# A hybrid scan, attention and expert kernel: image 1's attention with queries on partitions and probabilities turned by transposing DMA transfers

## The chip, the cores and the metric

The kernel runs on one core of one Trainium2 chip. Its time is the device time of one launch in microseconds (us), the median of several runs. The core has five engines that run their own instruction queues and wait for each other through semaphores: TensorE (PE: matmuls into PSUM, weight loads are shown apart as PEld), VectorE (DVE), ScalarE (ACT), GpSimd (POOL) and SyncE (SP, which here only issues DMA transfers). PSUM has eight banks of 512 f32 columns per partition.

## The reference, cut to what matters

```python
# --- layer 0 ---
x = x + conv_ref(group_norm(x), ...)          # a state-space scan in two directions
# --- layer 1 ---
t = to_tokens(x)                              # 2 images, 2304 tokens, 128 channels
t = t + attn_ref(layer_norm(t), w_qkv, w_out, b_out)
t = t + ffn_ref(layer_norm(t), router_w, router_b, expert_w, expert_b)

def attn_ref(x, w_qkv, w_out, b_out):         # 8 heads of 128 channels
    q, k, v = split_heads(x @ w_qkv)
    scores = einsum('bhid,bhjd->bhij', q, k) * 128 ** -0.5
    A = softmax(scores, axis=-1)
    z = einsum('bhij,bhjd->bhid', A, v)
    return merge_heads(z) @ w_out + b_out
```

The change lies in `attn_ref` for the second of the two images (image 1).

## The kernel before, in words

Phases follow each other with a barrier between them: `weight_phase` (the weights of q and k are multiplied into one matrix per head, those of v and the output into another), `stem_phase`, `scan_phase` (image 0's scan), `attention_phase` for image 0 (which also carries image 1's scan on VectorE, ScalarE and GpSimd), `attention_phase` for image 1 (which also carries image 0's router) and `expert_phase`. All engines' instruction orders are written out by hand in loops.

One attention phase has 8 heads times 6 column groups of W = 384 queries: NF = 48 turns, numbered T (or F). There are 2304 keys, in NT = 18 tiles of 128. An f32 operand is held as two f16 parts, `hi` and `lo`, and each product is three matmuls (hi·hi, hi·lo, lo·hi). One turn T before:

- `project` makes the 384 query columns (three matmuls), `take_q` on ScalarE and `low_q` on VectorE split them into `q_hi`, `q_lo`. It runs LEAD = 3 turns ahead.
- The scores are computed with the keys on partitions, `scores(T, kt)`: three matmuls of 384 columns for each of the 18 key tiles (lines 888 to 890). The exponential must have the maximum of each query subtracted, and a query is a column here, so it cannot be a bias of ScalarE. For this the kernel computes the hi·hi product a second time with the queries on partitions, `maxima(M, kt)` (line 904), reduces it on VectorE (`part_max`, line 1257; `whole_max`, lines 1263 and 1265), turns the negated maxima into a row with three matmuls (`max_row`, line 854) and copies it into partition 0 of `q_hi` (`take_row`, line 1064), whose key rows hold ones. So the maxima of a turn are computed about one turn early, and every matmul of the scores subtracts them.
- ScalarE computes each exponential twice out of PSUM: rounded to f16 (`p_hi`, line 1139) and in f32 (`p32`, line 1140); GpSimd subtracts one from the other over two key tiles at once (`p_lo`, line 1371).
- The probabilities have the keys on partitions, as the second product needs it: `weighted_sum` (lines 940 to 942) takes them straight from SBUF, three matmuls of 384 columns per key tile, LAG = 3 pairs of key tiles later.
- `output` multiplies by the output weights (line 873, f32; a column of ones in `vo` gives the sum of the probabilities), and `add_output` on VectorE divides and adds.

A turn thus has 18 × 7 matmuls of 384 columns. Two score banks, two maximum banks and two banks for the weighted sum are used in turn. In image 1's phase SP issues no DMA transfer.

## Time and profile before

| what | value |
|---|---|
| median of 3 runs | 3008.01 us (3004.4 to 3012.58) |
| the profiled execution's own time | 3011.4 us |
| its span (first to last instruction) | 3009.6 us |
| mean granted TensorE clock | 0.972 |
| busy share of the span | PE 92%, ACT 81%, POOL 77%, DVE 76% |
| image 1's attention phase | 1824.8 to 2928.2 us |

Matmuls overlap in the records (each of 384 columns is shown with 327 ns, and the next starts 0.16 us later), so the step from start to start tells what one costs. The records of ScalarE and VectorE overlap in the same way by about 0.1 us. A releaser in brackets is what ended an idle stretch.

### The profile page before, as it was taken

How to read it: one execution, taken by the hardware profiler on the slowest of the kernel's cores; microseconds unless marked ns; L12 is line 12 of the kernel's file. 1: busy time of each engine (PE TensorE's matmuls, PEld its weight loads, DVE VectorE, ACT ScalarE, POOL GpSimd, SP SyncE). 2: the span in 40 equal slices, each digit the busy share in tenths (PEclk: the TensorE clock that was granted, in tenths of full speed). 3: DMA queues.
4: the chain of work that ended last, by engine and by line, in shares of the span. 5: the costliest groups of instructions: out<-in, count | busy, mean ns of one | idle time of the engine just before them, and what ended most of it. 6: DMA issues, size and time to landing. Idle time of an engine off the chain costs nothing. (4 is left out here: it accounts for less than half of the span.)

```text
span 3009.6 us, 50112 instructions
## 1 busy us (share of the span) xinstructions
PE 2763.3 (92%) x16000; PEld 1521.8 (51%) x16000; DVE 2301.1 (76%) x4305; ACT 2423.8 (81%) x5127; POOL 2326.2 (77%) x1789
## 2 busy tenths in 40 slices
PE   4488777779999999999999998999999999999999
PEld 2122222345555555555555554666666666666654
DVE  6599999969999999999998986665555555555536
ACT  4355445459999999999999995888998989999886
POOL 1399999859999999999999994666666666666667
PEclk8699999979999999999999997999999999999999
DMA  2466666435555555555555540000000000000000
GB/s 81 125 165 158 158 164 160 132 97 130 133 131 129 135 128 137 128 136 128 135 128 133 131 116 1 1 1 1 1 1 1 1 1 1 1 1 1 1 1 32
DMA packets 67258, 244.07 MB, mean 81 GB/s; under 512 B 12338, under 2 KB 23602, under 8 KB 66483
## 3 DMA queue, kind: packets, MB, share of 16 engines
q1 hardware_dynamic: 66994, 240.87, 31.9%
q8 instruction: 127, 2.08, 0.3%
q14 instruction: 137, 1.11, 0.1%
HBM read 234.93 MB, written 5.90 MB: 80 GB/s over the span
## 5 line engine op out<-in xcount | busy, mean ns | idle before, releaser
L1371 POOL TENSOR_TENSOR p_lo<-p,p_hi 128x768 f16<-128x768 f32 x864 | 1421.6, 1645 | 450.8 <-ACT p L1140 450.6
L1257 DVE TENSOR_REDUCE max_parts<-max_ps 128x1 f32<-128x384 f32 x1728 | 941.8, 551 | 535.7 <-PE max_ps L904 508.3
L1139 ACT ACTIVATE p_hi<-s_ps,escale 128x384 f16<-128x384 f32 x1728 | 1017.8, 589 | 170.8 <-PE s_ps L890 111.6
L1140 ACT ACTIVATE p<-s_ps,escale 128x384 f32<-128x384 f32 x1728 | 1012.0, 586 | 0.0
L904 PE MATMUL max_ps<-xT_hi,q_hi 128*128 128x384 f16 x1728 | 569.6, 331 | 26.8 <-DVE max_parts L1257 20.4
L888 PE MATMUL s_ps<-q_hi,xT_hi 128*128 128x384 f16 x1728 | 566.1, 328 | 1.9 <-ACT p L1140 1.7
L940 PE MATMUL pv_ps<-p_hi,tok_hi 128*128 128x384 f16 x1728 | 563.9, 326 | 3.0 <-POOL p_lo L1371 0.7
L890 PE MATMUL s_ps<-q_hi,xT_lo 128*128 128x384 f16 x1728 | 564.3, 327 | 0.0
L889 PE MATMUL s_ps<-q_lo,xT_hi 128*128 128x384 f16 x1728 | 564.3, 327 | 0.0
L942 PE MATMUL pv_ps<-p_hi,tok_lo 128*128 128x384 f16 x1728 | 563.3, 326 | 0.0
L941 PE MATMUL pv_ps<-p_lo,tok_hi 128*128 128x384 f16 x1728 | 563.3, 326 | 0.0
L1353 POOL TENSOR_TENSOR ch<-h,xt 128x384 f32<-128x384 f32 x384 | 385.5, 1004 | 5.2 <-issue 5.1
L588 POOL TENSOR_TENSOR ch<-h,c_sb 128x512 f32<-128x512 f32 (+1 forms) x320 | 362.6, 1164 | 7.1 <-DVE h L562 6.9
L1166 DVE TENSOR_TENSOR_SCAN h<-da,state,dbx 128x384 f32<-128x384 f32 x320 | 321.1, 1003 | 5.8 <-ACT da L1040 3.8
L462 PE MATMUL delta_ps<-delta,pick 128*128 128x512 f32 (+1 forms) x640 | 296.2, 595 | 2.8 <-ACT da L521 2.3
L904 PEld LDWEIGHTS max_ps<-xT_hi,q_hi 128*128 128x128 f16 x1728 | 169.6, 98 | 180.1 <-DVE max_parts L1257 54.6
L521 ACT ACTIVATE da<-delta_ps,aneg 128x512 f32<-128x512 f32 (+1 forms) x240 | 154.2, 645 | 124.1 <-PE delta_ps L462 113.0
L888 PEld LDWEIGHTS s_ps<-q_hi,xT_hi 128*128 128x128 f16 x1728 | 169.5, 98 | 153.7 <-ACT p L1140 57.9
L1040 ACT ACTIVATE da<-rows,aneg 128x384 f32<-128x384 f32 x384 | 245.2, 639 | 0.0
L940 PEld LDWEIGHTS pv_ps<-p_hi,tok_hi 128*128 128x128 f16 x1728 | 169.0, 98 | 124.8 <-ACT z L1120 20.4
L890 PEld LDWEIGHTS s_ps<-q_hi,xT_lo 128*128 128x128 f16 x1728 | 169.3, 98 | 112.5 <-issue 1.0
L942 PEld LDWEIGHTS pv_ps<-p_hi,tok_lo 128*128 128x128 f16 x1728 | 169.1, 98 | 111.7
(235 smaller groups left out, 3122.2 us busy)
## 6 DMA issues: line engine op xcount, KB each, us to landing
rows<-rows_dram SPq DMA_DIRECT2D x384, 384.0 KB, 5.1
dx_rows<-rows_dram SPq DMA_DIRECT2D x256, 256.0 KB, 4.2
dx_rows<-rows_dram SPq DMA_DIRECT2D x64, 128.0 KB, 2.9
xin<-in_xin SPq DMA_DIRECT2D x1, 2304.0 KB
xres<-in_xin SPq DMA_DIRECT2D x2, 1152.0 KB, 7.3
out<-out_sb SPq DMA_DIRECT2D x8, 256.0 KB, 2.0
wqkvT<-in_wqkvT SPq DMA_DIRECT2D x1, 1536.0 KB, 6.6
rows_dram<-delta SPq DMA_DIRECT2D x2, 576.0 KB, 5.6
```

The costliest lines, as they stand in the source:

```text
L888: nc.tensor.matmul(o, xT_hi[:, keys], q_hi[:, q, :], start=True, stop=False)
L889: nc.tensor.matmul(o, xT_hi[:, keys], q_lo[:, q, :], start=False, stop=False)
L890: nc.tensor.matmul(o, xT_lo[:, keys], q_hi[:, q, :], start=False, stop=True).then_inc(s_ready, 1)
L904: nc.tensor.matmul(mps[:, n % 2, 0:W], q_hi[:, M % RING, i * P:(i + 1) * P], xT_hi[:, c * W:(c + 1) * W], start=True, stop=True).then_inc( ...
L940: nc.tensor.matmul(o, tok_hi[:, kt, :], hi, start=kt == 0, stop=False)
L941: nc.tensor.matmul(o, tok_hi[:, kt, :], lo, start=False, stop=False)
L942: mm = nc.tensor.matmul(o, tok_lo[:, kt, :], hi, start=False, stop=kt == NT - 1)
L1139: nc.scalar.activation(p_hi[:, n % PR, j, :], src, ACT.Exp, scale=sc).then_inc(exp_hi, 1)
L1140: nc.scalar.activation(p32[:, n % PR, j, :], src, ACT.Exp, scale=sc).then_inc(exp_in, 1)
L1257: nc.vector.tensor_reduce(mxp[:, M % 2, i, c:c + 1], mps[:, n % 2, 0:W], AX.X, ALU.max).then_inc(mx_part, 1)
L1353: nc.gpsimd.tensor_tensor(prod[:, n % HR, :], hh[:, n % HR, :], csb[:, c * W:(c + 1) * W], ALU.mult).then_inc(prod_in, 1)
L1371: nc.gpsimd.tensor_tensor(p_lo[:, n % PR], p32[:, n % PR], p_hi[:, n % PR], ALU.subtract).then_inc(lo_in, 1)
```

## The change: what it does

Image 1's attention gets a function of its own, `rows_attention_phase`; image 0's keeps the old code. The work is cut into NU = 144 units (n) of 128 queries, three to a turn F. Per unit:

- The scores are computed with the queries on partitions, in NK = 5 chunks of keys: four of 512 columns and one of 256 (`scores(n, c)`, three matmuls each). They turn through SBANKS = 6 PSUM banks, so chunk k may start only when the exponentials of chunk k − 6 are done.
- VectorE takes the maximum of each chunk from those same banks (`chunk_max`), then of the five, scales and negates it (`whole_max`). It is given to ScalarE as the bias of the exponentials. The separate `maxima`, `max_row` and `take_row` are gone.
- ScalarE computes each exponential twice as before, in the order of the chunks 0, 1, 2, 3, 4 (ORDER), into rings `p_hi` (PH = 3 units) and `p32` (PX = 4 chunks); GpSimd makes `p_lo` chunk by chunk.
- The probabilities now have the queries on partitions. SP issues two transposing DMA transfers per unit, one of `p_hi` and one of `p_lo`, each 128 × 2304 f16 (576 KB), from SBUF to SBUF into `pT_hi` and `pT_lo`.
- `weighted_sum` is the same 54 matmuls per turn as before, taken from the transposed copies, BEHIND = 5 units behind the scores.
- At the start the normalised tokens are turned into `xT_hi` and `xT_lo` by four such transfers in place of 18 transposes on TensorE.

```diff
--- before.py
+++ after.py
+KEYS = [(lo, min(lo + 512, L)) for lo in range(0, L, 512)]
+NK = len(KEYS)
+ORDER = [0, 1, 2, 3, 4]
+SBANKS = 6
+NU = NF * TC
+PH = 3
+PX = 4
+BEHIND = 5
...
+def score_banks():
+    banks = list(range(SBANKS))
+    for k in range(SBANKS, NU * NK):
+        n, e = divmod(k - SBANKS, NK)
+        banks.append(banks[n * NK + ORDER[e]])
+    return banks
+SCORE_BANKS = score_banks()
...
-def attention_phase(nc, m, s, b, scan, dram):
+def attention_phase(nc, m, s, dram):
...
+def rows_attention_phase(nc, m, s):
+    p_hi = flat[:, 0:PH * L // 2].bitcast(F16).rearrange("p (r l) -> p r l", r=PH)
+    p_lo = [x[:, lo:lo + L // 2].bitcast(F16) for x, lo in ((u, 0), (u, L // 2), (ur, 0))]
+    p32 = m.sb("p_rows", [P, PX, 512])
+    pT_hi = m.sb("pT_hi", [P, 2, NT, W], F16)
+    pT_lo = m.sb("pT_lo", [P, 2, NT, W], F16)
...
+    sps = m.ps("s_ps1", [P, SBANKS, BANK])
+    pvps = m.ps("pv_ps1", [P, BANK])
+    misc = m.ps("misc_ps1", [P, BANK])
...
+            def turn_tokens(to, of, j):
+                nine = slice(NT // 2 * j, NT // 2 * (j + 1))
+                return sp.dma_start_transpose(
+                    to[:, L // 2 * j:L // 2 * (j + 1)].rearrange("p (r t) -> p r t", r=NT // 2),
+                    of[:, nine, :].rearrange("p r c -> p (r c)"))
+            for j in range(2):
+                sp.wait_ge(hi_in, NC // 2 * (j + 1))
+                turn_tokens(xT_hi, tok_hi, j).then_inc(turned[j], 16)
+                sp.wait_ge(tok_in, NC * (j + 1))
+                turn_tokens(xT_lo, tok_lo, j).then_inc(turned[j], 16)
+            for n in range(NU):
+                F, i = divmod(n, TC)
+                at = slice(i * P, (i + 1) * P)
+                if i == 0 and F >= 2:
+                    sp.wait_ge(pv_done, F - 1)
+                sp.wait_ge(exp_hi, NK * n + NK)
+                sp.dma_start_transpose(pT_hi[:, F % 2, :, at], p_hi[:, n % PH, :]).then_inc(pT_hi_in[i], 16)
+                sp.wait_ge(lo_in, NK * n + NK)
+                sp.dma_start_transpose(pT_lo[:, F % 2, :, at], p_lo[n % PH]).then_inc(pT_lo_in[i], 16)
...
+            def scores(n, c):
+                F, i = divmod(n, TC)
+                k = NK * n + c
+                lo, hi = KEYS[c]
+                if i == 0 and c == 0:
+                    pe.wait_ge(ql_in, F + 1)
+                if k == 0:
+                    pe.wait_ge(t_in, NQ)
+                if k == 2:
+                    pe.wait_ge(turned[1], 32)
+                if k >= SBANKS:
+                    pe.wait_ge(exp_in, k - SBANKS + 1)
+                o = sps[:, SCORE_BANKS[k], 0:hi - lo]
+                qh, ql = q_hi[:, F % 2, i * P:(i + 1) * P], q_lo[:, F % 2, i * P:(i + 1) * P]
+                nc.tensor.matmul(o, qh, xT_hi[:, lo:hi], start=True, stop=False)
+                nc.tensor.matmul(o, qh, xT_lo[:, lo:hi], start=False, stop=False)
+                nc.tensor.matmul(o, ql, xT_hi[:, lo:hi], start=False, stop=True).then_inc(s_ready, 1)
+            def weighted_sum(n, first, last):
+                F, part = divmod(n - BEHIND, TC)
+                if not 0 <= F < NF:
+                    return
+                if part == 0 and first == 0:
+                    for i in range(TC):
+                        pe.wait_ge(pT_hi_in[i], 16 * (F + 1))
+                        pe.wait_ge(pT_lo_in[i], 16 * (F + 1))
+                    if F:
+                        pe.wait_ge(z_in, F)
+                    else:
+                        pe.wait_ge(tok_in, 2 * NQ)
+                for kt in range(NT // TC * part + first, NT // TC * part + last):
+                    hi, lo, o = pT_hi[:, F % 2, kt, :], pT_lo[:, F % 2, kt, :], pvps[:, 0:W]
+                    nc.tensor.matmul(o, tok_hi[:, kt, :], hi, start=kt == 0, stop=False)
+                    nc.tensor.matmul(o, tok_hi[:, kt, :], lo, start=False, stop=False)
+                    mm = nc.tensor.matmul(o, tok_lo[:, kt, :], hi, start=False, stop=kt == NT - 1)
+                    if kt == NT - 1:
+                        mm.then_inc(pv_done, 1)
...
+            for n in range(NU + 6):
+                T, i = divmod(n, TC)
+                if n < NU:
+                    scores(n, 0)
+                if i == 0 and T + 1 < NF:
+                    project(T + 1)
+                if i == 1 and has_group(T):
+                    turn_x2(T - 1)
+                if i == 2 and 0 <= T - 2 < NF:
+                    output(T - 2)
+                weighted_sum(n, 0, 3)
+                if n < NU:
+                    scores(n, 1)
+                weighted_sum(n, 3, 4)
+                if n < NU:
+                    scores(n, 2)
+                weighted_sum(n, 4, 5)
+                if i == 2 and has_group(T):
+                    logits(T - 1)
+                if n < NU:
+                    scores(n, 3)
+                weighted_sum(n, 5, 6)
+                if n < NU:
+                    scores(n, 4)
...
+            for n in range(NU + 4):
+                T, i = divmod(n, TC)
+                F = (n - BEHIND - 1) // TC
+                if n == 24:
+                    act.wait_ge(route.less_top, 1)
+                    nc.scalar.activation(route.ex, route.ex, ACT.Exp).then_inc(route.exp, 1)
+                for e in range(NK):
+                    c, k = ORDER[e], NK * n + e
+                    if n < NU:
+                        lo, hi = KEYS[c]
+                        src = sps[:, SCORE_BANKS[NK * n + c], 0:hi - lo]
+                        if e == 0:
+                            act.wait_ge(mneg_in, n + 1)
+                        if e == 0 and n >= PH:
+                            act.wait_ge(pT_hi_in[i], 16 * T)
+                        if k >= PX:
+                            act.wait_ge(lo_in, k - PX + 1)
+                        nc.scalar.activation(p_hi[:, n % PH, lo:hi], src, ACT.Exp, scale=head(T),
+                                             bias=mneg[:, n % 2:n % 2 + 1]).then_inc(exp_hi, 1)
+                    if e == NK - 1 and i == 0 and 0 <= F < NF:
+                        take_z(F)
+                    if n < NU:
+                        nc.scalar.activation(p32[:, k % PX, 0:hi - lo], src, ACT.Exp, scale=head(T),
+                                             bias=mneg[:, n % 2:n % 2 + 1]).then_inc(exp_in, 1)
+                    if e == 0 and i == 2 and T + 2 < NF:
+                        take_q(T + 2)
...
+            def chunk_max(n, c):
+                if n >= NU:
+                    return
+                k = NK * n + c
+                lo, hi = KEYS[c]
+                v.wait_ge(s_ready, k + 1)
+                nc.vector.tensor_reduce(mxp[:, n % 2, c:c + 1], sps[:, SCORE_BANKS[k], 0:hi - lo], AX.X,
+                                        ALU.max).then_inc(mx_part, 1)
+            def whole_max(n):
+                if n >= NU:
+                    return
+                v.wait_ge(mx_part, (NK + 1) * n + NK)
+                nc.vector.tensor_reduce(mx[:, n % 2:n % 2 + 1], mxp[:, n % 2, :], AX.X, ALU.max).then_inc(mx_part, 1)
+                v.wait_ge(mx_part, (NK + 1) * n + NK + 1)
+                nc.vector.tensor_scalar(mneg[:, n % 2:n % 2 + 1], mx[:, n % 2:n % 2 + 1], head(n // TC), -1.0,
+                                        ALU.mult, ALU.mult).then_inc(mneg_in, 1)
...
+            low_q(0)
+            for n in range(NU + 6):
+                T, i = divmod(n, TC)
+                chunk_max(n, 0)
+                chunk_max(n, 1)
+                if i == 0 and T + 1 < NF:
+                    low_q(T + 1)
+                if i == 1 and has_group(T):
+                    take_x2(T - 1)
+                if i == 2 and 0 <= T - 2 < NF:
+                    add_output(T - 2)
+                    if T - 2 >= (H - 1) * NC:
+                        statistics(T - 2)
+                chunk_max(n, 2)
+                if i == 0 and has_group(T):
+                    shift_x2(T - 1)
+                if n == 22:
+                    v.wait_ge(lg_in, NQ)
+                if 22 <= n < 30:
+                    route.step(v, 2 * (n - 22))
+                    route.step(v, 2 * (n - 22) + 1)
+                chunk_max(n, 3)
+                if i == 2 and has_group(T):
+                    take_logits(T - 1)
+                chunk_max(n, 4)
+                whole_max(n)
...
+            for n in range(NU):
+                T, i = divmod(n, TC)
+                for e in range(NK):
+                    lo, hi = KEYS[ORDER[e]]
+                    k = NK * n + e
+                    if e == 0 and n >= PH:
+                        pool.wait_ge(pT_lo_in[i], 16 * T)
+                    pool.wait_ge(exp_in, k + 1)
+                    nc.gpsimd.tensor_tensor(p_lo[n % PH][:, lo:hi], p32[:, k % PX, 0:hi - lo], p_hi[:, n % PH, lo:hi],
+                                            ALU.subtract).then_inc(lo_in, 1)
...
-            attention_phase(nc, Mem(nc, part), s, 0, True, dram)
+            attention_phase(nc, Mem(nc, part), s, dram)
...
-            attention_phase(nc, Mem(nc, part), s, 1, False, dram)
+            rows_attention_phase(nc, Mem(nc, part), s)
```

Lines that only change names are left out, as are the parts of the new function that repeat the old one (token sums, layer norm, router).

TensorE's queue in the middle of image 1's phase, one key tile before: three score matmuls (L888 to L890), the one for the maxima, three of the weighted sum.

```order
L888 MATMUL s_ps<-q_hi,xT_hi 128x384
L889 MATMUL s_ps<-q_lo,xT_hi 128x384
L890 MATMUL s_ps<-q_hi,xT_lo 128x384
L904 MATMUL max_ps<-xT_hi,q_hi 128x384
L940 MATMUL pv_ps<-p_hi,tok_hi 128x384
L941 MATMUL pv_ps<-p_lo,tok_hi 128x384
L942 MATMUL pv_ps<-p_hi,tok_lo 128x384
```

The same queue now, from the fourth chunk of one unit to its short fifth one (L1479 to L1481 are the scores, L1498 to L1500 the weighted sum).

```order
L1479 MATMUL s_ps<-xT_hi,q_hi 128x512
L1480 MATMUL s_ps<-xT_lo,q_hi 128x512
L1481 MATMUL s_ps<-xT_hi,q_lo 128x512
L1498 MATMUL pv_ps<-pT_hi,tok_hi 128x384
L1499 MATMUL pv_ps<-pT_lo,tok_hi 128x384
L1500 MATMUL pv_ps<-pT_hi,tok_lo 128x384
L1479 MATMUL s_ps<-xT_hi,q_hi 128x256
L1480 MATMUL s_ps<-xT_lo,q_hi 128x256
L1481 MATMUL s_ps<-xT_hi,q_lo 128x256
```

The matmul for the maxima is gone, and the short chunk is the last of a unit's scores.

ScalarE's queue now, with what each instruction waits for: the end of one unit and the start of the next (`xt` holds `p_hi`, `p_rows` is `p32`).

```order
L1596 ACTIVATE xt<-s_ps,max_neg,escale 128x256 [waits p_lo_ready1]
L1556 COPY z<-pv_ps 128x384 [waits out_ps_ready1,pv_done1]
L1601 ACTIVATE p_rows<-s_ps,max_neg,escale 128x256
L1596 ACTIVATE xt<-s_ps,max_neg,escale 128x512 [waits p_lo_ready1,pT_hi_landed1,max_neg_ready1]
L1601 ACTIVATE p_rows<-s_ps,max_neg,escale 128x512
```

The first exponential of a unit waits for the unit's whole maximum, for the ring of `p32` and for the transfer of the unit three before.

VectorE's queue now, from one unit's maximum to the next one's.

```order
L1615 TENSOR_REDUCE max_parts<-s_ps 128x1 [waits scores_ready1] x3
L1623 TENSOR_REDUCE maximum<-max_parts 128x1 [waits max_part_then_whole_ready1]
L1625 TENSOR_SCALAR max_neg<-maximum,escale 128x1 [waits max_part_then_whole_ready1]
L1615 TENSOR_REDUCE max_parts<-s_ps 128x1 [waits scores_ready1] x2
```

The two small instructions stand between the last chunk's maximum and ScalarE's next unit.

## Rows read from the trace of the kernel before

**Rows 1.** Length, busy time of PE, PEld, DVE, ACT, POOL, clock, DMA share, GB/s.

```profile
200.00:400.00 200.00, 157.06 (x496) 46.59 (x494) 196.34 (x215) 100.46 (x249) 188.34 (x153) 0.98 0.63 160
...
1824.00:1864.00 40.00, 29.19 (x158) 20.75 (x159) 24.40 (x89) 18.35 (x45) 11.08 (x12) 0.67 0.01 1
1864.00:2900.00 1036.00, 1032.29 (x6495) 629.79 (x6494) 592.37 (x1251) 928.50 (x1826) 690.94 (x421) 1.00 0.00 1
```

**Rows 2.** Groups in 1864 to 2900: count, busy us, mean ns, idle before.

```profile
L1371 POOL TENSOR_TENSOR p_lo<-p,p_hi 128x768 f16<-128x768 f32 x421 | 691.4, 1642 | 350.4 <-ACT p L1140 350.4
...
L1257 DVE TENSOR_REDUCE max_parts<-max_ps 128x1 f32<-128x384 f32 x846 | 464.4, 556 | 438.9 <-PE max_ps L904 429.0
L904 PE MATMUL max_ps<-xT_hi,q_hi 128*128 128x384 f16 x846 | 276.8, 328 | 3.6 <-DVE max_parts L1257 3.6
...
L1265 DVE TENSOR_SCALAR max_neg<-maximum 128x3 f16<-128x3 f32 x47 | 39.8, 847 | 1.6
```

**Rows 3.** ScalarE in order of time: first exponential, two copies of z, last exponential.

```profile
1864.60 0.58 ACT L1139 ACTIVATE p_hi<-s_ps,escale 128x384 f16<-128x384 f32 x1 [0.48 <-PE s_ps L890]
...
2823.85 0.48 ACT L1120 COPY z<-pv_ps 128x384 f32<-128x384 f32 x1
...
2846.02 0.48 ACT L1120 COPY z<-pv_ps 128x384 f32<-128x384 f32 x1
...
2920.92 0.57 ACT L1140 ACTIVATE p<-s_ps,escale 128x384 f32<-128x384 f32 x1
```

**Rows 4.** TensorE, ScalarE and GpSimd in order of time around 2127.

```profile
2125.61 0.58 ACT L1139 ACTIVATE p_hi<-s_ps,escale 128x384 f16<-128x384 f32 x1
...
2126.09 0.58 ACT L1140 ACTIVATE p<-s_ps,escale 128x384 f32<-128x384 f32 x1
...
2126.73 0.33 PE L888 MATMUL s_ps<-q_hi,xT_hi 128*128 128x384 f16 x1
...
2126.75 1.64 POOL L1371 TENSOR_TENSOR p_lo<-p,p_hi 128x768 f16<-128x768 f32 x1 [0.66 <-ACT p L1140]
...
2127.06 0.33 PE L890 MATMUL s_ps<-q_hi,xT_lo 128*128 128x384 f16 x1
...
2127.42 0.58 ACT L1139 ACTIVATE p_hi<-s_ps,escale 128x384 f16<-128x384 f32 x1 [0.75 <-PE s_ps L890]
```

**Rows 5.** Groups in 200 to 650 (scan, start of image 0's attention): other widths.

```profile
L521 ACT ACTIVATE da<-delta_ps,aneg 128x512 f32<-128x512 f32 x159 | 109.3, 687 | 73.0 <-PE delta_ps L462 67.5
L539 DVE TENSOR_TENSOR dbx<-b_ps,dx_rows 128x512 f32<-128x512 f32 x159 | 107.2, 676 | 3.8 <-issue 3.8
...
L521 ACT ACTIVATE da<-delta_ps,aneg 128x256 f32<-128x256 f32 x48 | 22.3, 475 | 32.8 <-PE delta_ps L462 28.0 <-DVE h L562 4.6
L539 DVE TENSOR_TENSOR dbx<-b_ps,dx_rows 128x256 f32<-128x256 f32 x48 | 19.5, 408 | 0.0
...
L1360 POOL TENSOR_TENSOR tok_lo<-ch,tok_hi 128x384 f16<-128x384 f32 x6 | 5.5, 911 | 12.7 <-ACT tok_hi L1099 12.7
```

**Rows 6.** VectorE in order of time: first maxima of image 1, their negation, last instruction.

```profile
1847.69 1.01 DVE L1257 TENSOR_REDUCE max_parts<-max_ps 128x1 f32<-128x384 f32 x2
...
1860.90 0.17 DVE L1263 TENSOR_REDUCE maximum<-max_parts 128x3 f32<-128x18 f32 x1
1861.10 0.17 DVE L1265 TENSOR_SCALAR max_neg<-maximum 128x3 f16<-128x3 f32 x1
...
2927.85 0.31 DVE L1250 BATCH_NORM_AGGREGATE ln_mv<-ln_stats 128x2 f32<-128x6 f32 x3
```

**Rows 7.** The negation (VectorE) beside a running instruction of GpSimd.

```profile
2129.69 1.65 POOL L1371 TENSOR_TENSOR p_lo<-p,p_hi 128x768 f16<-128x768 f32 x1 [1.30 <-ACT p L1140]
...
2130.38 0.98 DVE L1265 TENSOR_SCALAR max_neg<-maximum 128x3 f16<-128x3 f32 x1
```

**Rows 8.** DMA issues: transfers, KB each, median us from issue to landing.

```profile
xres<-in_xin SPq DMA_DIRECT2D x2, 1152.0 KB, 7.3
...
rows_dram<-delta SPq DMA_DIRECT2D x2, 576.0 KB, 5.6
rows_dram<-xin SPq DMA_DIRECT2D x2, 576.0 KB, 8.3
```

More of the change, by code:

```diff
@@ L782, in tile @@
     def tile(T):
[L783 removed]
+        return (T % NC) * TC
     def is_turn(T):
@@ L1092, in _ @@
                     take_q(0)
-                if scan and k == 7:
+                if k == 7:
                     take_c(0, pvps[:, 0])
@@ L1330, in _ @@
                         part_max(M, kt)
-                    if not scan:
-                        image0(T, kp)
                     if T == 0 and kp == 0:
@@ L1364, in _ @@
                 for kp in range(KP):
-                    if scan and kp:
+                    if kp:
                         times_c(DT * T + kp - 1)
```

550 lines of the change are left out of this document (355 added, 195 removed).

## The prediction, as put on record before the kernel ran

> **What bounds the kernel now.** I read the table of stretches first [rows 1]: from 1864 to 2900 TensorE is busy 1032.3 of 1036.0 us at the full clock (granted 1.00, the 2.4 GHz level), ScalarE 928.5, GpSimd 690.9, VectorE 592.4. Next the groups of that stretch [rows 2]: TensorE's idle time before the maxima's matmul is 3.6 us in all, while VectorE idles 429 us and GpSimd 350 us for others. So TensorE's instruction count sets the pace of image 1's phase. In order of time, one turn of 384 queries takes 2846.02 − 2823.85 = 22.17 us [rows 3]. Two matmuls of 384 columns step 0.33 us, so one costs 0.165, over long stretches 0.1625 [rows 4]; 18 × 7 of them are 20.5 us of the turn, the rest, 1.7 us, is project, the f32 output matmuls, the row of maxima and small waits. ScalarE is close behind, and this matters: take work from TensorE and ScalarE, or a chain through it, becomes the bound.
>
> **TensorE, removed and kept.** One of seven matmuls goes: 18 × 0.1625 = 2.9 us per turn, 48 × 2.9 = 140 us. The scores keep their columns (per unit 2304 × 3, three units a turn), and the weighted sum its 54 matmuls. The new turn costs TensorE 18 × 6 × 0.1625 = 17.55 plus at most those 1.7: 19.2 us or less. If TensorE stayed the bound, the kernel would gain the whole 140 us. I do not expect that.
>
> **ScalarE.** Records of 384 columns last 0.58 us and the next starts 0.48 us later [rows 4], so 0.10 overlaps. For 512 and 256 columns the scan phase shows 687 and 475 ns [rows 5]; I take 0.59 and 0.38 from start to start. A unit is 2 × (4 × 0.59 + 0.38) = 5.5 us, a turn 16.5 plus the copies of q and z, 0.38 each: 17.2 us. Not the bound by itself either.
>
> **The chain that I take as the bound.** The six score banks hold one unit and one chunk more. The fifth chunk of the next unit may start when the fourth of this one has been read by both exponentials, and the next unit's first exponential needs the maximum over all five. Counting from a unit's first exponential:
> - the fourth chunk's second exponential starts at 3 × 1.18 + 0.59 = 4.13 and ends 0.69 later, at 4.82;
> - a semaphore: ScalarE's record ends at 2126.67 and GpSimd starts at 2126.75 [rows 4], 0.07: 4.89;
> - three matmuls of 256 columns, 256/384 × 0.1625 each, 0.33, and from the last one's stream to the reader 0.20 (2127.06 to 2127.42, less 0.16) [rows 4]: 5.42. TensorE is free by then, since chunk four was allowed 1.18 us earlier and with the weighted sum's three matmuls takes 0.64 + 0.49;
> - VectorE's maximum of 256 columns: 0.556 for 384 [rows 2], less 128 × 1.05 ns (676 and 408 ns for 512 and 256) [rows 5], 0.42: 5.84;
> - the maximum of the five: 0.20 from start to start [rows 6]: 6.04;
> - the negation: 0.17 while GpSimd is idle [rows 6], so 6.21, and with a semaphore 6.28.
> The fifth pair of exponentials, only 0.76 us long, covers little of this: ScalarE is through at 5.5.
>
> There is one more wait. The negation took 847 ns on average in the middle of the phase, against 170 [rows 2, 6]. One instance starts at 2130.38 and ends at 2131.36, just after GpSimd's instruction, at 2131.34 [rows 7]. So it stands still until GpSimd's running instruction is over. This is what the Trainium skill says (SBUF — State Buffer, Who interferes with whom): a tensor_scalar with both operands in SBUF can take the port pair that VectorE shares with GpSimd, and whoever comes second is blocked until the first is done. The trace agrees, and by a rule without the lock the unit would be 6.28 us. In the new code GpSimd has chunk four from 4.89 on; a chunk of 512 takes 1.155 us and one of 256 0.67 (911 ns for 384 and 1642 for 768, so 1.90 ns a column) [rows 2, 5]. It changes from chunk four to chunk five at 6.05, just when the negation comes at 6.04. If that loses, it waits to 6.72, and the next unit starts at 6.87. So a unit is 6.28 to 6.87 us; I take 6.7, because the measured average says that it usually waits. The copy of q sits between the first pair once a turn and shifts everything by 0.37; the copy of z falls behind the fourth pair and is covered. A turn is 3 × 6.7 + 0.37 = 20.5 us.
>
> The sum: first to last exponential is now 1864.60 to 2921.49, 1056.9 us [rows 3]; it becomes 48 × 20.5 = 984, a gain of 73 us.
>
> **Start.** Before the first exponential stand 18 maxima, from 1847.69, the negation at 1861.10, its row and a copy [rows 6, 3], at a mean granted clock of 0.67 [rows 1]. They go. In their place come the transfers of the tokens, the second pair of which waits for GpSimd's low parts, then five score chunks and their maxima. I take a gain of 11 us; ends: a gain of 15 and a loss of 5.
>
> **End.** Now 6.7 us pass from the last exponential to the end of the phase at 2928.16 [rows 3, 6]. Of these 18 × 0.1625 = 2.9 are the rest of the weighted sum and 3.8 the copy of z, the output, adding and statistics. Then it is 0.7 for GpSimd, 5 for the transfer (below), 54 × 0.1625 = 8.8 for a whole weighted sum that nothing covers, and again 3.8: 18.3, a loss of about 11 us; with a landing of 8.3 us, 15.
>
> **Image 0's router** on VectorE: six groups of three tensor_scalars, each up to 0.8 us by the lock, fall between chunks three and four, in front of the chain. 6 × 1 = 6 us; ends 0 and 15.
>
> Together 73 + 11 − 11 − 6 = 67 us off the profiled execution's own 3011.4: 2944. The median of the runs stands 3.4 us below it: 2940.
>
> **The transposing transfers**, which no trace here shows. A unit issues two of 128 × 2304 f16, 590 kB each. Both are on one queue, so they may take U/2 = 3.35 us each before they set the pace. The scan phase moved 160 GB/s at a DMA share of 0.63 [rows 1], that is 254 GB/s at full share, 2.3 us for one; this is my value for the moving. The load of 1152 KB landed after 7.3 us [rows 8]; 4.6 of these are moving at that rate, so 2.7 are fixed, and a transfer lands after 5.0 us. From above: transfers of the same size landed after 5.6 and 8.3 us [rows 8]. If all of 5.6 were occupancy, a unit would be 11.2 us and the kernel some 550 us slower. At 2.3 they are hidden: the low part of a turn's last unit is ready 1.2 us after ScalarE is through with it (6.72 against 5.5), and TensorE wants it one unit and one chunk of scores after that point, 6.7 + 0.64 = 7.3, so the transfer has 6.1 us.
>
 No run here shows either yet.
>
> **The rivals.**
> A, the forecast: the chain through the fifth chunk, 2940, own range 2900 to 2970. Chance 0.62.
> B, slower: the transfers set the pace. Its place is SP's queue in the middle of the phase; it decides from 3.35 us a transfer, and from 3.67 the gain is gone (2 × 3.67 × 144 = 1057). At 4.0, between the 2.3 and the 5.6 of the rows, a unit is 8.0 and the kernel is 3011 + (1152 − 1057) = 3106; at 3.8 it is about 3050. For it: a transfer that must write 256-byte pieces into 384-column rows is no plain one. Against it: the queue is otherwise empty in this phase, with a DMA share of 0.00 [rows 1]. Chance 0.27, of which 0.03 falls under 3.6 us (still faster) and 0.03 about the break-even.
> C, slower: the transfers keep up but land late, 8.3 us as in the rows. TensorE then waits 2.3 us or more at each turn's head with the next scores behind it, 48 × 2.3 = 110 us: about 3050. Chance 0.05.
> D, no gain: the chain is longer than its parts (VectorE behind, TensorE late with chunk five because the weighted sum stands in front of it), 7.2 us a unit instead of 6.7: 144 × 0.5 = 72 us back, 3012. For it: each step that I took is the shortest in its rows. Against: TensorE has 1.3 us of slack a turn. Chance 0.04, three quarters of it within the bound.
> E: the lock never bites and chain parts overlap, 6.28 a unit: 144 × 0.42 = 60 us more, 2880. Chance 0.02.
>
> **How the numbers follow.** A measurement of this kernel tells about 0.3%, 9 us, from no change. Faster: 0.62 + 0.03 + 0.02 = 0.67. Within: 0.03 + 0.03 = 0.06. Slower: 0.21 + 0.05 + 0.01 = 0.27. The range has to take in A, C and the nearer part of B: 2895 to 3085 leaves out E and the part of B above 3.9 us a transfer, some 0.15. The likeliest case's own range is 2900 to 2970.
>
> **What would show it.** Copies of z about 20.5 us apart; ScalarE's first exponential of a unit waiting for the negation about 1 us, 144 times; the negation's mean well above 170 ns; TensorE idle before the 256-column and the first 512-column scores; its clock still at the upper level. I am wrong if SP's transfers follow each other without a gap and TensorE or ScalarE wait for their landing, if z comes every 22 us or more, or if the phase's first exponential comes no earlier than 40 us after its start.

## The result, and the profile after

The changed kernel takes 3019.2 us (median of 7 runs, 3017.08 to 3023.63), the kernel before 3008.0 us in the same comparison. The ratio is 1.0038, its 95% interval 1.0025 to 1.0052. So the change costs 0.4%, where 2940 us had been forecast.

The profiled executions say where. The span grows by 3021.1 − 3009.6 = 11.5 us: image 1's phase is 12.5 us longer, it begins 2.1 us earlier, and 1.1 us come after it. First the stretches of the changed kernel's trace: length, busy time of PE, PEld, DVE, ACT and POOL, clock, DMA share, GB/s.

```profile
1822.70:1852.48 29.78, 21.89 (x132) 17.49 (x132) 15.52 (x76) 15.60 (x38) 11.27 (x12) 0.79 0.22 40
...
1864.00:2900.00 1036.00, 943.87 (x5046) 465.81 (x5046) 584.27 (x1272) 927.71 (x1493) 738.42 (x701) 1.00 0.90 160
2917.10:2938.55 21.45, 13.04 (x66) 7.82 (x66) 4.08 (x20) 0.85 (x2) 0.95 (x2) 0.74 0.30 56
```

TensorE is no longer busy throughout (943.9 of 1036.0 us, 1032.3 in [rows 1]), at the same full clock, 2.4 GHz. But ScalarE is as busy as before, 927.7 against 928.5 us, although it does the same exponentials with fewer and wider instructions. Against the marks of the phase before [rows 3, 6]:

| Part of image 1's phase | before | after | change | forecast |
|---|---|---|---|---|
| table load to the first exponential | 1824.73 to 1864.60 | 1822.66 to 1852.48 | −10.1 | −11 |
| first to last exponential | 1056.9 | 1064.6 | +7.7 | −73, and +6 for the router |
| last exponential to the end | 6.7 | 21.5 | +14.8 | +11 |

The two ends are as forecast, within 4 us. The middle is 75 us off. It is not uniform: the copies of z, one a turn, are 21.93 us apart in the middle of the kernel before and 21.78 in the changed one. Two of the changed one's:

```profile
2420.43 0.52 ACT L1556 COPY z<-pv_ps 128x384 f32<-128x384 f32 x1
...
2442.21 0.52 ACT L1556 COPY z<-pv_ps 128x384 f32<-128x384 f32 x1
```

The regular turn is thus 1.28 us longer than the forecast's 20.5, and 48 × 1.28 = 61 us of the miss. The other 13 lie in irregular turns: the first eight intervals between copies are 22.8 to 24.2 us long and exceed eight regular ones by 15.3 us; image 0's router and the shifting of its token groups run there.

Now the groups of the same stretch, 1864 to 2900: count, busy us, mean ns, idle before.

```profile
L1601 ACT ACTIVATE p_rows<-s_ps,max_neg,escale 128x512 f32<-128x512 f32 x560 | 443.8, 792 | 0.0
L1596 ACT ACTIVATE xt<-s_ps,max_neg,escale 128x512 f16<-128x512 f32 x561 | 443.2, 790 | 108.3 <-DVE max_neg L1625 108.3
L1762 POOL TENSOR_TENSOR u<-p_rows,xt 128x512 f16<-128x512 f32 x373 | 431.7, 1157 | 160.8 <-ACT p_rows L1601 150.1
L1615 DVE TENSOR_REDUCE max_parts<-s_ps 128x1 f32<-128x512 f32 x561 | 386.5, 690 | 409.7 <-PE s_ps L1481 409.5
...
L1479 PE MATMUL s_ps<-xT_hi,q_hi 128*128 128x512 f16 x561 | 216.0, 385 | 87.2 <-ACT p_rows L1601 84.2
...
L1596 ACT ACTIVATE xt<-s_ps,max_neg,escale 128x256 f16<-128x256 f32 x140 | 84.9, 606 | 0.0
...
L1625 DVE TENSOR_SCALAR max_neg<-maximum,escale 128x1 f32<-128x1 f32 x140 | 30.0, 214 | 5.0
```

Two rows matter. An exponential of 512 columns takes 790 ns and one of 256 606, where the forecast had taken 687 and 475 [rows 5]. Look at the operands: the rows of the scan had `aneg`, one column of 128 values; here there are two, `max_neg` and `escale`. And the negation of the maximum takes 214 ns, not 170 and not 847 [rows 2, 6].

The transfers, by issue (median us to landing), two of them on SP's queue, and the one group of matmuls that ever waited for one (in the whole phase):

```profile
pT_hi<-xt SPq DMA_TRANSPOSE x144, 4.8
pT_lo<-u SPq DMA_TRANSPOSE x96, 4.7
```

```profile
2398.88 2.75 SPq L1407 DMA_TRANSPOSE pT_hi<-xt  x1
2401.68 2.79 SPq L1409 DMA_TRANSPOSE pT_lo<-u  x1
...
L1498 PE MATMUL pv_ps<-pT_hi,tok_hi 128*128 128x384 f16 x864 | 282.4, 327 | 5.0 <-DMA pT_lo<-ur 5.0
```

They land 4.8 us after issue (forecast 5.0), occupy the queue 2.77 us each (the median; forecast 2.3; 590 kB in 2.77 us are 213 GB/s), and TensorE waits for them 5.0 us in all.

The chain, in one unit of the changed kernel, in order of time: engine, line, operation, and in brackets the idle time before it.

```profile
2414.66 0.78 ACT L1596 ACTIVATE xt<-s_ps,max_neg,escale 128x512 f16<-128x512 f32 x1 [0.58 <-DVE max_neg L1625]
2415.34 0.77 ACT L1601 ACTIVATE p_rows<-s_ps,max_neg,escale 128x512 f32<-128x512 f32 x1
2416.00 0.78 ACT L1596 ACTIVATE xt<-s_ps,max_neg,escale 128x512 f16<-128x512 f32 x1
2416.66 0.78 ACT L1601 ACTIVATE p_rows<-s_ps,max_neg,escale 128x512 f32<-128x512 f32 x1
...
2419.31 0.81 ACT L1601 ACTIVATE p_rows<-s_ps,max_neg,escale 128x512 f32<-128x512 f32 x1
2419.98 0.60 ACT L1596 ACTIVATE xt<-s_ps,max_neg,escale 128x256 f16<-128x256 f32 x1
...
2420.18 0.28 PE L1479 MATMUL s_ps<-xT_hi,q_hi 128*128 128x256 f16 x1
...
2420.72 0.42 DVE L1615 TENSOR_REDUCE max_parts<-s_ps 128x1 f32<-128x256 f32 x1 [0.33 <-PE s_ps L1481]
2421.18 0.16 DVE L1623 TENSOR_REDUCE maximum<-max_parts 128x1 f32<-128x5 f32 x1
2421.37 0.21 DVE L1625 TENSOR_SCALAR max_neg<-maximum,escale 128x1 f32<-128x1 f32 x1
2421.62 0.78 ACT L1596 ACTIVATE xt<-s_ps,max_neg,escale 128x512 f16<-128x512 f32 x1 [0.20 <-DVE max_neg L1625]
```

This is the forecast's chain, link by link: the fourth pair ends 5.46 us after the unit's first exponential (forecast 4.82), then 0.06 to the matmuls (0.07), 0.54 to VectorE (0.53), 0.46 (0.42), 0.19 (0.20), and 0.25 for the negation and its semaphore (0.24). Together 6.96; the chain without the lock was put at 6.28. All of the difference but 0.04 is in the exponentials, whose starts are 0.66 apart, not 0.59.

The first guess at what stretches the chain, and its rivals:

**Theory T1:** each [128,1] operand has a fixed price, about 0.09 us in each of 1440 exponentials, and these stand in the chain. **T2:** the transfers, with a DMA share of 0.90, slow ScalarE or set the pace. **T3:** ScalarE's length is slack, and VectorE's order and the wait for the maximum decide. In what follows the turn is read from the starts of the copies of z in the regular part, and every time stands beside the kernel before on the same chip.

### The profile page after: what moved, and what is told of

Its sections match the earlier page's. It is cut to its first block and busy times, and to the rows that moved or that the text cites. A ratio compares the mean times of both kernels' runs of the same rounds, so it can differ in the third digit from the quotient of the medians.

```text
span 3021.1 us, 46935 instructions
## 1 busy us (share of the span) xinstructions
PE 2672.0 (88%) x14542; PEld 1355.2 (45%) x14542; DVE 2295.2 (76%) x4346; ACT 2424.8 (80%) x4785; POOL 2375.0 (79%) x2077
## 5 line engine op out<-in xcount | busy, mean ns | idle before, releaser
L1615 DVE TENSOR_REDUCE max_parts<-s_ps 128x1 f32<-128x512 f32 (+1 forms) x720 | 456.0, 636 | 453.1 <-PE s_ps L1481 448.3
L1289 POOL TENSOR_TENSOR p_lo<-p,p_hi 128x768 f16<-128x768 f32 x432 | 712.2, 1649 | 95.3 <-ACT p L1106 95.1
L1762 POOL TENSOR_TENSOR u<-p_rows,xt 128x512 f16<-128x512 f32 (+1 forms) x480 | 506.8, 1060 | 180.5 <-ACT p_rows L1601 163.2
L1596 ACT ACTIVATE xt<-s_ps,max_neg,escale 128x512 f16<-128x512 f32 (+1 forms) x720 | 542.3, 753 | 115.0 <-DVE max_neg L1625 115.0
L1105 ACT ACTIVATE p_hi<-s_ps,escale 128x384 f16<-128x384 f32 x864 | 513.5, 594 | 65.5 <-PE s_ps L887 53.8
L1601 ACT ACTIVATE p_rows<-s_ps,max_neg,escale 128x512 f32<-128x512 f32 (+1 forms) x720 | 545.7, 758 | 0.0
L1177 DVE TENSOR_REDUCE max_parts<-max_ps 128x1 f32<-128x384 f32 x864 | 467.7, 547 | 95.2 <-PE max_ps L901 77.8
L1106 ACT ACTIVATE p<-s_ps,escale 128x384 f32<-128x384 f32 x864 | 513.3, 594 | 0.0
L1479 PE MATMUL s_ps<-xT_hi,q_hi 128*128 128x512 f16 (+1 forms) x720 | 263.2, 366 | 99.4 <-ACT p_rows L1601 91.2
L901 PE MATMUL max_ps<-xT_hi,q_hi 128*128 128x384 f16 x864 | 284.6, 330 | 16.8 <-DVE max_parts L1177 11.4
L1498 PE MATMUL pv_ps<-pT_hi,tok_hi 128*128 128x384 f16 x864 | 282.4, 327 | 5.0 <-DMA pT_lo<-ur 5.0
L885 PE MATMUL s_ps<-q_hi,xT_hi 128*128 128x384 f16 x864 | 283.2, 328 | 1.6 <-ACT p L1106 1.5
L1500 PE MATMUL pv_ps<-pT_hi,tok_lo 128*128 128x384 f16 x864 | 282.3, 327 | 0.0
```

The costliest lines, as they stand in the source:

```text
L1105: nc.scalar.activation(p_hi[:, n % PR, j, :], src, ACT.Exp, scale=sc).then_inc(exp_hi, 1)
L1106: nc.scalar.activation(p32[:, n % PR, j, :], src, ACT.Exp, scale=sc).then_inc(exp_in, 1)
L1177: nc.vector.tensor_reduce(mxp[:, M % 2, i, c:c + 1], mps[:, n % 2, 0:W], AX.X, ALU.max).then_inc(mx_part, 1)
L1289: nc.gpsimd.tensor_tensor(p_lo[:, n % PR], p32[:, n % PR], p_hi[:, n % PR], ALU.subtract).then_inc(lo_in, 1)
L1596: nc.scalar.activation(p_hi[:, n % PH, lo:hi], src, ACT.Exp, scale=head(T), bias=mneg[:, n % 2:n % 2 + 1]).then_inc(exp_hi, 1)
L1601: nc.scalar.activation(p32[:, k % PX, 0:hi - lo], src, ACT.Exp, scale=head(T), bias=mneg[:, n % 2:n % 2 + 1]).then_inc(exp_in, 1)
```

## The experiments

**1. Without the bias operand.** The maximum is not subtracted; every wait stays.

```
- src, ACT.Exp, scale=head(T), bias=mneg[:, n % 2:n % 2 + 1])
+ src, ACT.Exp, scale=head(T))
```

> Both exponentials of image 1 lose their bias operand (the maximum is then not subtracted, so the probabilities are other numbers); every wait stays, the wait for the negated maximum too. Theory T1: a [128,1] operand for the bias has a fixed price of about 0.08 us in each of 1440 exponentials, and these lie in the chain that sets the pace. Then records of 512 and 256 columns fall from 790 and 606 ns to about 690 and 475-520, the step from start to start from 0.665 to about 0.59, the fourth pair ends 8 x 0.08 = 0.63 us earlier in each unit, 144 x 0.63 = 91 us if nothing else is late; TensorE with 19.2 us or less a turn leaves a little less room: 2930 to 2955 us. Rival T2: the exponentials are slow because two transfers a unit fill the DMA engines and write into the same memory, and the transfers set the pace: records stay at about 0.79 and the time within 10 us of 3019. Rival T3: the order of VectorE's work and the wait for the maximum set the pace and ScalarE's duration is slack: records shorter, wait for the negation longer by the same amount, time 3000 to 3019.

2948.1 us, ratio 0.9798 [0.9782, 0.9813]; the turn is 20.17. ScalarE's groups in 1900 to 2780:

```profile
L1600 ACT ACTIVATE p_rows<-s_ps,escale 128x512 f32<-128x512 f32 x512 | 362.7, 708 | 0.0
L1596 ACT ACTIVATE xt<-s_ps,escale 128x512 f16<-128x512 f32 x512 | 360.7, 704 | 146.5 <-DVE max_neg L1623 146.5
```

704 instead of 790 ns, 71 us gone, as T1 says and the others don't. The wait for the negation grows from 90 to 147 us in that stretch; so a part of the 91 us that T1 gives at most is lost again there, as T3 has it for the whole.

**2. The scale folded into q.** The computation is complete; the exponentials keep only the bias.

```
- nc.scalar.copy(q_hi[:, F % 2, :], misc[:, 0:W])
+ nc.scalar.mul(q_hi[:, F % 2, :], misc[:, 0:W], head(F))
- nc.vector.tensor_tensor(q_lo.., misc.., q_hi.., ALU.subtract)
+ nc.vector.scalar_tensor_tensor(out=q_lo.., in0=misc.., scalar=head(F), in1=q_hi.., op0=ALU.mult, op1=ALU.subtract)
- src, ACT.Exp, scale=head(T), bias=mneg[..])      # both exponentials
+ src, ACT.Exp, bias=mneg[..])
```

> Nothing of the computation is left out: the head's scale is multiplied into q when it is split (ScalarE's copy becomes a multiplication by the head's column, VectorE's low part a scalar_tensor_tensor), so the exponentials have an immediate scale and only the bias operand. T1: it is the number of [128,1] operands that has the price, not the bias as such: records of about 690 ns, the same gain as without the bias, 2930 to 2955, and then faster than the kernel before (3008) by about 2%. If the bias alone were dear: records stay at 790 and the time at 3019. T2 and T3 as for the kernel without bias: 3000 to 3019.

2948.3 us, ratio 0.9801 [0.9784, 0.9818], turn 20.18. The same gain from the other operand: it is their number that costs. The groups in 1900 to 2780, and a unit in order of time:

```profile
L1601 ACT ACTIVATE p_rows<-s_ps,max_neg 128x512 f32<-128x512 f32 x510 | 360.6, 707 | 0.0
L1596 ACT ACTIVATE xt<-s_ps,max_neg 128x512 f16<-128x512 f32 x511 | 358.9, 702 | 143.8 <-DVE max_neg L1625 143.8
...
2151.44 0.69 ACT L1596 ACTIVATE xt<-s_ps,max_neg 128x512 f16<-128x512 f32 x1 [0.71 <-DVE max_neg L1625]
2152.03 0.68 ACT L1601 ACTIVATE p_rows<-s_ps,max_neg 128x512 f32<-128x512 f32 x1
2152.60 0.69 ACT L1596 ACTIVATE xt<-s_ps,max_neg 128x512 f16<-128x512 f32 x1
2153.17 0.70 ACT L1601 ACTIVATE p_rows<-s_ps,max_neg 128x512 f32<-128x512 f32 x1
...
2157.68 0.69 ACT L1596 ACTIVATE xt<-s_ps,max_neg 128x512 f16<-128x512 f32 x1 [0.31 <-DVE max_neg L1625]
...
2164.99 0.69 ACT L1596 ACTIVATE xt<-s_ps,max_neg 128x512 f16<-128x512 f32 x1 [1.84 <-DVE max_neg L1625]
```

Steps of 0.57 us, and a unit of 2157.68 − 2151.44 = 6.24: the forecast's chain without the lock, 6.28. The next unit, during which VectorE adds an output, takes 7.31.

**3. No operand at all**, scale folded in and bias left out (the maximum is not subtracted).

> The scale is folded into q and the bias is left out too (the maximum is not subtracted), so the exponentials have no [128,1] operand; all waits stay, the one for the negated maximum too. T1 with a price per operand: the start-to-start step of 512 columns was 0.665 with two operands and 0.57 with one, so 0.48 with none, 256 columns 0.26; a unit 4.3 us on ScalarE; the fourth pair ends 0.75 us earlier. The chain would give 48 x 3 x 0.7 = 100 us against 2948, but TensorE (19.2 to 19.8 us of 20.5 a turn) takes over: 30 to 60 us less, 2888 to 2918. Rival: the price is a step that only the first operand pair has, and an immediate bias goes the same way: records 700, 2948.

2912.4 us, ratio 0.9688 [0.9669, 0.9706], turn 19.47.

```profile
L1596 ACT ACTIVATE xt<-s_ps 128x512 f16<-128x512 f32 x531 | 329.8, 621 | 212.8 <-DVE max_neg L1623 212.8
...
2153.04 0.61 ACT L1596 ACTIVATE xt<-s_ps 128x512 f16<-128x512 f32 x1
2153.52 0.62 ACT L1600 ACTIVATE p_rows<-s_ps 128x512 f32<-128x512 f32 x1
2154.00 0.63 ACT L1596 ACTIVATE xt<-s_ps 128x512 f16<-128x512 f32 x1
```

The record is 621 ns and the step 0.48 us. Two, one and no operand: steps of 0.66, 0.57 and 0.48. The price is 0.09 us per operand, and linear. The Trainium skill states it (ScalarE: Activation LUTs, What ACT_TABLE_LOAD costs): each [128,1] pointer operand adds about 93 ns to an activation. The records agree: 790, 704 and 621 ns are 86 and 83 ns apart. The time gains less the second time, 36 us against 71. The three units of a turn show where: from two operands to one and to none, the plain unit takes 6.96, 6.24 and 5.92 us, the one with the copy of q 7.34, 6.64 and 6.33, the one in which an output is added 7.48, 7.30 and 7.21. The last hardly follows the exponentials. With no operand the plain unit stays 0.4 us above the 5.5 that the chain would give; TensorE is then busy 846.3 of 880 us, near its own limit (experiment 6).

**4. The operand in the kernel before:** `bias=zero[:]`, a column of zeros, in both its exponentials. Its attention function serves both images, so both got it, not image 1 alone as my expectation says.

> The kernel before, with one thing added: both exponentials of image 1 get a bias operand, a column of zeros, so the result is the same. Theory T1: each record of 384 columns gets about 0.09 us longer (0.58 to 0.67) and the step of 0.48 us becomes 0.57; 12 x 3 exponentials a turn x 0.09 = 3.2 us more on ScalarE, which is 19.9 of 22.17 us busy a turn by the stretch's row, so ScalarE fills and may pass TensorE: 36 x 0.57 + 0.76 = 21.3 us a turn, still under 22.17: time within 10 us of 3008, at most 20 us more. Rival: what makes the exponentials slow in the changed kernel is something else there (memory traffic, wider rows): records stay at 0.58.

3096.0 us (two runs), ratio 1.0293 [1.0269, 1.0316]. The group in 1900 to 2780:

```profile
L1140 ACT ACTIVATE p_hi<-s_ps,zero,escale 128x384 f16<-128x384 f32 x679 | 458.2, 675 | 28.0 <-PE s_ps L891 27.8
```

675 instead of 584 ns in that stretch, so the price belongs to the operand and not to the changed kernel's traffic or widths. The time needs splitting. Image 1's phase begins at 1896.31 instead of 1824.73: 72 of the 86 us between the two spans are image 0's, whose attention runs beside image 1's scan and where ScalarE is now busy 199.1 of 200 us (1000 to 1200). In image 1 the regular turn goes from 21.93 to 22.29, 48 × 0.36 = 17 us, of which irregular turns take back 3. That is within what was expected of image 1. Of the 36 × 0.09 = 3.2 us more on ScalarE a turn most was slack beside TensorE's work, but not all.

**5. One transfer instead of two.** The low part's transfer goes; the weighted sum reads `pT_hi` in its place.

```
- sp.wait_ge(lo_in, NK * n + NK)
- sp.dma_start_transpose(pT_lo[:, F % 2, :, at], p_lo[n % PH]).then_inc(pT_lo_in[i], 16)
```

> The transposing transfers of the low parts are left out, and the weighted sum reads the high part's tile in their place (so the low part of the probabilities is not in the result); its waits go to GpSimd's semaphore instead. T1: the queue is off the path; time within 6 us of 3019, exponentials' records unchanged at about 790 ns, DMA share from 0.90 to about 0.45. T2: half of the traffic gone; if it slowed the exponentials, their records fall towards 690 and the time by 50 to 90 us, 2930 to 2970; if it set the pace, the unit falls to what ScalarE and TensorE need, 20 us a turn, about 2940.

3016.4 us, ratio 1.0029 [1.0018, 1.0040]. The stretch 1900 to 2780 and ScalarE's group in it:

```profile
1900.00:2780.00 880.00, 807.18 (x4331) 400.90 (x4332) 495.13 (x1074) 789.53 (x1272) 628.06 (x597) 1.00 0.45 81
...
L1591 ACT ACTIVATE xt<-s_ps,max_neg,escale 128x512 f16<-128x512 f32 x476 | 376.0, 790 | 90.1 <-DVE max_neg L1620 90.1
```

Half of the traffic (DMA share 0.45, 81 GB/s) and the same 790 ns, the same turn of 21.78. T2 falls.

**6. The maximum of the unit before.** A unit's exponentials subtract the previous unit's maximum and don't wait for their own.

```
+ act.wait_ge(mx_part, (NK + 1) * n + c + 1)
- act.wait_ge(mneg_in, n + 1)
+ act.wait_ge(mneg_in, max(n, 1))
- bias=mneg[:, n % 2:n % 2 + 1]
+ bias=mneg[:, max(n - 1, 0) % 3:max(n - 1, 0) % 3 + 1]
```

> The exponentials of a unit use the negated maximum of the unit before (so the numbers subtracted are others) and wait for it and for the maximum of their own chunk instead of the negation of their own unit. T1 with the chain through the fifth chunk: without the wait ScalarE runs through, 6.22 us a unit and 0.75 for the copies, 19.4 us a turn, TensorE 19.2 or less; since chunk order and banks still bind a little, 19.6 to 20.5 us instead of 21.8: 48 x 1.3 to 2.2 = 62 to 105 us less, 2915 to 2957. ScalarE's wait for VectorE's negation (115 us now) goes to nearly nothing. T2 (transfers set the pace, 7.3 us a unit whatever ScalarE does): time within 10 us of 3019 and the wait moves to the transfers. T3: as T1 here.

2924.2 us, ratio 0.9724 [0.9705, 0.9743], turn 20.06. ScalarE is busy 859.0 of 880 us: with two operands it is the bound itself as soon as the wait is gone. So I combined this with the folded scale:

> Scale folded into q, and the exponentials subtract the maximum of the unit before. In the kernel with the old maximum alone ScalarE ran without waits, 20.04 us a turn = 3 x 6.22 and the copies and 0.45 of idle before q. With 5.5 us a unit ScalarE needs 17.4 a turn. Theory T1: TensorE is next, 19.2 us a turn by my bound, 48 x 0.8 = 40 us less than 2924: 2880 to 2900. Rival T2: the transfers are the next limit (DMA share 1.00 at 176 GB/s at 20.0 us a turn): no change against 2924, 2915 to 2930.

2898.8 us, ratio 0.9639 [0.9623, 0.9654], turn 19.48.

```profile
1900.00:2780.00 880.00, 849.65 (x4869) 479.70 (x4868) 539.05 (x1219) 765.60 (x1430) 701.60 (x671) 1.00 1.03 181
```

A DMA share of 1.03 looks like a full set of engines, so the same kernel without the low part's transfer:

> The kernel of the run before this one without the low part's transfers (the weighted sum reads the high part's tile in their place). T1, TensorE next: the same time as the run before within 8 us (the end of the phase saves up to 3). T2, transfers next: 15 to 40 us less than the run before it.

2886.7 us, ratio 0.9605 [0.9591, 0.9618]. The turn is 19.48 again. The transfers do not set the pace even here, although 12 us less is more than the 8 that were expected of T1. Of the 12 us some 6 are at the end: the last interval between copies of z falls from 17.98 to 11.61, since only one transfer stands before the last weighted sum. Single turns that are 0.1 to 0.6 us longer in the kernel with both transfers make 1.2, image 1's phase begins 2.5 us earlier (1817.66 for 1820.12), before anything that differs, and 2 more pass up to the first copy of z. The bound of 19.5 us a turn is near TensorE's own work: it is busy 849.65 of 880 us, that is 18.8 us a turn, which fits the forecast's "19.2 us or less", and once a turn it still waits about 0.6 us for ScalarE to free a score bank (27.3 us in 44 times).

**7. The short chunk first,** `ORDER = [4, 0, 1, 2, 3]`, alone and with the scale folded in.

> Only the table of the exponentials' order: the chunk of 256 keys first instead of last, nothing else changed. Theory T1: the chain through the fifth score chunk has the fourth pair in it when the order is plain, since the fifth chunk's scores of the next unit go where that pair has read; with the short chunk first, its own bank is free early, the last score chunk needs one pair less ahead of it and the full pair of 512 covers more of the maximum. By the rows 0.3 to 0.5 us less a unit would be most; GpSimd's and the transfers' order is unchanged: 5 to 20 us less than 3019, so 2999 to 3014. Rival: the unit is bound elsewhere (VectorE's three maxima behind the addition of the output), then no change, 3015 to 3023. Rival: the long last pair makes the low part late by 0.3 us and a transfer becomes late: some us slower.

2998.3 us, ratio 0.9974 [0.9965, 0.9982], turn 21.37, 0.41 less. The direction is the chain's, and the time is just past the best that was expected, 2999. But the fourth pair to be read then ends 2 × (0.66 − 0.45) = 0.42 us earlier in every unit, and the turn gains that only once: the unit with the copy of q is 0.43 us shorter, the plain one 0.11, and the one with an output is 0.13 longer. What holds the other two was not traced.

> Scale folded into q and the short chunk first. If the order's gain is a part of the same chain, it adds to the gain of the folded scale (2948): 2935 to 2945. If TensorE (19.2 us a turn of now 20.5) or the transfers bind by then: 2945 to 2950.

2955.6 us, ratio 0.9832 [0.9819, 0.9846]: 7 us more than the folded scale alone, where a gain or nothing was expected. One line of its waits in 1900 to 2780 names what is new:

```profile
ACT z L1556 <- PE pv_ps L1500: 18.1, 36, 0.6
```

The copy of z stands ahead of the last pair's second exponential. With the short chunk first the last pair is a chunk of 512, and ScalarE reaches the copy before TensorE has the sum: 0.5 us of waiting in 36 of some 40 turns, in front of the read that frees a bank. With the order alone, where the exponentials are longer, there is no such wait. The turn is 20.40, 0.22 more than 20.18. That this wait is the whole of the loss was not tested.

**8. The folded scale in the old attention.** The expectations' U1 and U2 are two views of the kernel before: TensorE alone sets its pace, or ScalarE's lengths count in part.

> The kernel before with nothing but the scale folded into q, in both images (its attention serves both), so its exponentials have no [128,1] operand instead of one. Nothing of the computation is left out. The question is what one operand is worth in the old design, after a second one cost it 90 us. Theory U1, TensorE alone sets its pace: records of 384 columns fall from 580 to about 490 ns, ScalarE idles more, the time stays within 10 us of 3006. Theory U2, TensorE and ScalarE are coupled by the few score banks, so that each exponential's length counts in part although TensorE is busy nearly throughout: a turn costs TensorE at least 20.5 us by its 126 matmuls plus 0.7 or so for project and output, of 22.1 now, so up to 0.9 us a turn, 48 turns an image: 20 to 80 us less for both images.

3029.6 us, ratio 1.0076 [1.0059, 1.0093]: slower. In image 1 the turn goes from 21.93 to 21.80, −6 us: TensorE is the bound there, which is U1. But image 1's phase begins 22 us later (1846.45). The changed kernel with it in both images shows the same:

> The changed kernel with the scale folded into q in image 1 (as in the kernel at 2948) and in image 0's attention too. Nothing is left out. U1: 2948 again. U2: 10 to 40 us less than 2948, half of what the old kernel gains in both its images.

2975.0 us, ratio 0.9895 [0.9880, 0.9910], with a phase of image 1 that begins at 1846.57 instead of 1818.14. (Kernels that are alike up to there begin it between 1817.7 and 1824.7.) Both misses are image 0's attention beside the scan, where TensorE, VectorE, ScalarE and GpSimd are all over 90% busy: from 1000 to 1200 us ScalarE's busy time falls from 189 to 166 us, and TensorE's from 199 to 193. Shorter exponentials came with a slower stretch. Its regular turn goes from 23.85 to 24.41 us in both kernels. The groups of 1000 to 1200 in the kernel before, and then with the folded scale:

```profile
L1265 DVE TENSOR_SCALAR max_neg<-maximum 128x3 f16<-128x3 f32 x8 | 1.9, 234 | 0.3
...
L1266 DVE TENSOR_SCALAR max_neg<-maximum 128x3 f16<-128x3 f32 x8 | 7.7, 961 | 0.3
L904 PE MATMUL max_ps<-xT_hi,q_hi 128*128 128x384 f16 x147 | 48.0, 327 | 6.6 <-DVE max_parts L1258 6.6
```

One negation of the latter, with GpSimd's instruction beside it:

```profile
1017.55 1.01 POOL L1356 TENSOR_TENSOR ch<-h,xt 128x384 f32<-128x384 f32 x1
1017.62 0.97 DVE L1266 TENSOR_SCALAR max_neg<-maximum 128x3 f16<-128x3 f32 x1
```

The old negation of 128x3 is back in the lock that the prediction describes. Before, it comes as GpSimd's running instruction is about to end and takes 0.23 us; now it comes 0.07 us after one has started and lasts until 0.03 us after its end. That is 0.73 us more on VectorE once a turn, and TensorE, which waited 0.7 us in this stretch before its matmuls for the maxima, now waits 6.6 us in 8 times for VectorE. A turn loses 0.56 us. The low part of q is also 0.06 us longer (592 for 532 ns). This is read from the traces; no run was made that moves the negation alone.

## Why the prediction was wrong

- **The step that failed: ScalarE's cadence.** "For 512 and 256 columns the scan phase shows 687 and 475 ns; I take 0.59 and 0.38 from start to start." The rows are right, for one operand; the changed exponentials have two. Measured 0.66 and 0.45. The fourth pair ends 0.64 us late in each unit, so 3 × 0.64 = 1.9 us a turn and 92 us in all. This was never listed among the added costs of the change, and no rival had it. Experiments 1 to 4 show it from both sides.
- **The chain** through the fifth chunk was the right mechanism. Its other links were within 0.04 us, and it is 6.24 us with one operand against 6.28. Rival D, "each step that I took is the shortest in its rows", names the outcome, but had chance 0.04 and looked for the length in the wrong place: in VectorE and TensorE, not in the exponentials.
- **The lock** was wrong in the other direction. 6.7 was taken for the unit because the negation had a mean of 847 ns; the new one takes 211 to 215 ns in all 144 cases, also in the 79 in which an instruction of GpSimd was running when it began. So what one instruction of 128x3 into f16 showed did not carry over to one of 128x1 in f32; which of the differences decides is not shown. That hid 3 × 0.42 = 1.3 us a turn. (The upper end of that range, 6.87, is also some 0.06 too high by its own rows: 0.02 from GpSimd's end to the negation's and 0.07 for a semaphore give 6.81.) Other instructions of VectorE do still get long beside GpSimd; from the groups of 1864 to 2900 after:

```profile
L1665 DVE TENSOR_SCALAR x_groups<-t,ln_mv,rstd 128x127 f32<-128x127 f32 x18 | 14.9, 880 | 0.0
...
L634 DVE TENSOR_TENSOR best<-cand,first 128x144 f32<-128x144 f32 x2 | 2.4, 1214 | 0.0
```

  The second kind takes 298 ns in the kernel before, and the first 334 ns where it starts before GpSimd's instruction.
- **The output unit** was missing. A turn is 7.48 + 7.34 + 6.96 us from 2399.84 on: the copy of q is in one unit (0.38, as forecast), and in the unit that adds an output the f32 matmuls of TensorE and VectorE's four instructions put another 0.5 us in front of the last maxima. Sum: 20.5 + 1.9 + 0.5 − 1.3 = 21.6 of the 21.78 measured; 0.12 more are the 0.04 of the chain's other links, in three units.
- **That 2948 with one operand stands so close to the forecast's 2940 is in part chance:** there the missing lock (−1.3 us a turn) and the unlisted output unit (+1.1) nearly balance.
- **The turn of before** was read from one pair of copies, 22.17 us [rows 3]. The regular one is 21.93; that pair lies among the last turns, which have the statistics too. It did no harm, as the sum used first to last exponential.
- **Right:** the start (−10.1 for −11), landing after 4.8 us for 5.0, the transfers hidden, so rivals B and C fall, TensorE's work of at most 19.2 us a turn, and its clock. The trace shows 2.77 us a transfer, under the 3.35 from which it would matter. Of the two statements of the Trainium skill (DMA: Bandwidth & Descriptors) the one gave 2.3 and is nearer; the estimate from the other, 3.8, would have decided and did not hold here. **Off by a few us:** the end (+14.8 for +11; two transfers follow each other there) and the irregular turns, for which 6 us stood and 19 came. The kernel before has such turns too (its first seven intervals exceed seven regular ones by 8.5 us), and a forecast of 48 even turns left them out.

## What to carry to other kernels

Before a row's duration is taken for a new instruction, compare the operand lists, not the width alone: a column operand for scale or bias costs as much on ScalarE as some 110 columns do (0.09 us, at (0.66 − 0.45) / 256 us a column). A constant factor is better folded into a smaller operand that is written anyway, as q here: that alone turned 3019 into 2948 us and beats both kernels. Where a chain through several engines sets the pace, an instruction's price counts once for each time it stands in the chain; and a saving in one stage may come with a loss in another, so look at each stage's own marks. A maximum that only guards the exponential may be an older one if its wait is what costs (2899 us), as long as the data keeps the exponentials in range; a kernel for any data would need a guard.
